# Paired score matmuls, channel-half state chunks and query copies on ScalarE in a fused Mamba and mixture-attention layer

## The diff under test

The two heads of a step are projected together: one matmul gives the queries of both (64 rows each), one their keys, with the transposed weights `wq_t` and `wk_t` in place of `m_qk`. The scores of a head then contract 64 rows, the first head on rows 0 to 63 and the second on rows 64 to 127, and their four matmuls alternate between the two; scores of both heads are issued at even slots, into three banks in turn. ScalarE copies queries and keys in place of VectorE. The state chunks run through all 16 states of channel half 0, then through those of half 1, so each chunk loads its own B and C rows; both halves use one bank Y, added to `y` in the middle of the body (step "half" at slot 19.5) and at the gate. The start of the kernel transposes Wq and Wk instead of multiplying them.

```diff
         d_skip = sb("d_skip", [P, HALF])
-        m_qk = sb("m_qk", [P, H, DM])
+        wq_t = sb("wq_t", [P, H // 2, P])
+        wk_t = sb("wk_t", [P, H // 2, P])
         wv_t = sb("wv_t", [P, NE * DH])
...
-        Y = [bank("Y0"), bank("Y1")]
-        S = [bank("S0"), bank("S1")]
+        Y = bank("Y")
+        S = [bank("S0"), bank("S1"), bank("S2")]
         Q, PT, O, X = bank("Q"), bank("PT"), bank("O"), bank("X")
...
             plan(t + 4.5 if c < NCH - 1 else 31.0, ("M1", "sum", c))
+        plan(19.5, ("M1", "half"))
         for e in ENGINES:
...
                 elif (stage, name) == ("M1", "chunk"):
-                    if a[0] % 2 == 0:
-                        g = a[0] // 2
-                        rows = bc_dram[k, 2 * g:2 * g + 2, :]
-                        if g == 0:
-
-                            sp.wait_ge(s_dtx.sem, s_dtx.at(k, 1))
-                        else:
-                            sp.wait_ge(s_bm.sem, s_bm.at(k, 2 * (g - 1)))
-                        sp.dma_start(Bb[:, g % 2], grow(rows, 0, P)).then_inc(s_bb[g % 2].sem, 16)
-                        rows = bc_dram[k, NS + 2 * g:NS + 2 * g + 2, :]
-                        sp.wait_ge(s_cm.sem, s_cm.at(k, 2 * (g - 1)))
-                        sp.dma_start(Cb[:, g % 2], grow(rows, 0, P)).then_inc(s_cb[g % 2].sem, 16)
+                    c = a[0]
+                    g = c % (NCH // 2)
+                    rows = bc_dram[k, 2 * g:2 * g + 2, :]
+                    if c == 0:
+
+                        sp.wait_ge(s_dtx.sem, s_dtx.at(k, 1))
+                    else:
+                        sp.wait_ge(s_bm.sem, s_bm.at(k, c - 1))
+                    sp.dma_start(Bb[:, c % 2], grow(rows, 0, P)).then_inc(s_bb[c % 2].sem, 16)
+                    rows = bc_dram[k, NS + 2 * g:NS + 2 * g + 2, :]
+                    sp.wait_ge(s_cm.sem, s_cm.at(k, c - 1))
+                    sp.dma_start(Cb[:, c % 2], grow(rows, 0, P)).then_inc(s_cb[c % 2].sem, 16)
                 elif (stage, name) == ("M2", "gate"):
...
                     c = a[0]
-                    m = c % 2
-                    if c < 2:
-                        pe.wait_ge(s_y1.sem, s_y1.at(k, m - 1))
+                    m, g = divmod(c, NCH // 2)
+                    if g == 0:
+                        pe.wait_ge(s_y1.sem, s_y1.at(k, m))
                     pe.wait_ge(s_cm.sem, s_cm.at(k, c + 1))
                     for j in range(2):
-                        last = nc.tensor.matmul(Y[m][:, :], ident, bx[:, c % 3, j, :], start=(c < 2 and j == 0),
-                                                stop=(c >= NCH - 2 and j == 1))
+                        last = nc.tensor.matmul(Y[:, :], ident, bx[:, c % 3, j, :], start=(g == 0 and j == 0),
+                                                stop=(g == NCH // 2 - 1 and j == 1))
                     last.then_inc(s_nr.sem, 1)
...
-                s, h = divmod(2 * n, H)
+                s, a = divmod(n, H // 2)
                 if n == 0:
                 pe.wait_ge(s_qs.sem, s_qs.at(k, n))
-                for j in range(2):
-                    last = nc.tensor.matmul(Q[:, j * L:(j + 1) * L], m_qk[:, h + j, :], hT2[:, s * L:(s + 1) * L],
+                for j, w in enumerate((wq_t, wk_t)):
+                    last = nc.tensor.matmul(Q[:, j * L:(j + 1) * L], w[:, a, :], hT2[:, s * L:(s + 1) * L],
                                             start=True, stop=True)
...
-            def scores(k, i):
-                s = i // H
-                pe.wait_ge(s_qs.sem, s_qs.at(k, i // 2 + 1))
-                pe.wait_ge(s_ex.sem, s_ex.at(k, i - 1))
+            def scores(k, n):
+
+                pe.wait_ge(s_qs.sem, s_qs.at(k, n + 1))
+                pe.wait_ge(s_ex.sem, s_ex.at(k, 2 * n - 1 if n else 0))
                 for it in range(2):
-                    last = nc.tensor.matmul(S[i % 2][:, it * L:(it + 1) * L], qs[:, i // 2 % 2, i % 2, it * P:(it + 1) * P],
-                                            hT2[:, s * L:(s + 1) * L], start=True, stop=True)
-                last.then_inc(s_sc.sem, 1)
+                    for e in range(2):
+                        rows = slice(e * DH, (e + 1) * DH)
+                        last = nc.tensor.matmul(S[(2 * n + e) % 3][:, it * L:(it + 1) * L], qs[rows, n % 2, 0, it * P:(it + 1) * P],
+                                                qs[rows, n % 2, 1, :], start=True, stop=True)
+                        if it:
+                            last.then_inc(s_sc.sem, 1)
...
                         turn_probs(k, i)
-                        if i + 2 < SLOTS:
-                            scores(k, i + 2)
+                        if i % 2 == 0 and i + 2 < SLOTS:
+                            scores(k, i // 2 + 1)
                     if follow and i == SLOTS - 1:
...
                             step(b, stage, *a)
-                if follow:
-                    scores(k + 1, 1)
                 if heads:
...
                     c = a[0]
-                    g, m = divmod(c, 2)
+                    m, g = divmod(c, NCH // 2)
                     if c == 0:
...
                 for it in range(2):
-                    last = nc.scalar.activation(Pm[:, i % 2, it, :], S[i % 2][:, it * L:(it + 1) * L], ACT.Exp,
+                    last = nc.scalar.activation(Pm[:, i % 2, it, :], S[i % 3][:, it * L:(it + 1) * L], ACT.Exp,
                                                 bias=nmax[:, i % 2, it:it + 1], accum_out=lsum[:, s, it, h:h + 1])
                 last.then_inc(s_ex.sem, 1)
+
+            def copy_q(k, n):
+                act.wait_ge(s_q.sem, s_q.at(k, n + 1))
+                act.wait_ge(s_sc.sem, s_sc.at(k, 2 * n - 2))
+                nc.scalar.activation(qs[:, n % 2, :, :].rearrange("p j t -> p (j t)"), Q[:, :], ACT.Copy).then_inc(s_qs.sem, 1)
...
                         copy_probs(k, i)
+                        if i % 2 == 0 and i + 4 < SLOTS:
+                            copy_q(k, i // 2 + 2)
                         if i and i % 4 == 0:
...
                             step(b + LAG[stage], stage, *a)
+                    if follow and i == SLOTS - 2:
+                        copy_q(k + 1, 0)
                 if follow:
...
                     copy_attn(k, 7)
+                if follow:
+                    copy_q(k + 1, 1)
...
                     c = a[0]
-                    g, m = divmod(c, 2)
+                    m = c // (NCH // 2)
                     if c == 0:
                         dve.wait_ge(s_dtx.sem, s_dtx.at(k, 1))
-                    dve.wait_ge(s_bb[g % 2].sem, s_bb[g % 2].at(k, 16 * (g // 2 + 1)))
+                    dve.wait_ge(s_bb[c % 2].sem, s_bb[c % 2].at(k, 16 * (c // 2 + 1)))
                     dve.wait_ge(s_nr.sem, s_nr.at(k, max(c - 2, 0)))
-                    nc.vector.tensor_tensor(bx[:, c % 3], grow(dtx[:, m, :], 1, 2), Bb[:, g % 2], ALU.mult).then_inc(s_bm.sem, 1)
+                    nc.vector.tensor_tensor(bx[:, c % 3], grow(dtx[:, m, :], 1, 2), Bb[:, c % 2], ALU.mult).then_inc(s_bm.sem, 1)
                     dve.wait_ge(s_dA.sem, s_dA.at(k, c + 1))
...
                     c = a[0]
-                    g = c // 2
                     dve.wait_ge(s_scan.sem, s_scan.at(k, c + 1))
-                    dve.wait_ge(s_cb[g % 2].sem, s_cb[g % 2].at(k, 16 * (g // 2 + 1)))
-                    nc.vector.tensor_tensor(bx[:, c % 3], bx[:, c % 3], Cb[:, g % 2], ALU.mult).then_inc(s_cm.sem, 1)
+                    dve.wait_ge(s_cb[c % 2].sem, s_cb[c % 2].at(k, 16 * (c // 2 + 1)))
+                    nc.vector.tensor_tensor(bx[:, c % 3], bx[:, c % 3], Cb[:, c % 2], ALU.mult).then_inc(s_cm.sem, 1)
+                elif (stage, name) == ("M1", "half"):
+                    dve.wait_ge(s_nr.sem, s_nr.at(k, NCH // 2))
+                    dve.wait_ge(s_y0.sem, s_y0.at(k, 2))
+                    nc.vector.tensor_tensor(y[:, 0, :], y[:, 0, :], Y[:, :], ALU.add).then_inc(s_y1.sem, 1)
                 elif (stage, name) == ("M2", "gate"):
                     dve.wait_ge(s_y0.sem, s_y0.at(k, 2))
-                    for m in range(HALF):
-                        nc.vector.tensor_tensor(y[:, m, :], y[:, m, :], Y[m][:, :], ALU.add).then_inc(s_y1.sem, 1)
+                    nc.vector.tensor_tensor(y[:, 1, :], y[:, 1, :], Y[:, :], ALU.add).then_inc(s_y1.sem, 1)
                     dve.wait_ge(s_y1.sem, s_y1.at(k, 2))
...
                 dve.wait_ge(s_hTn.sem, s_hTn.at(k, 2))
-                dve.wait_ge(s_sc.sem, s_sc.at(k, 0))
+                dve.wait_ge(s_q.sem, s_q.at(k, 0))
                 nc.vector.tensor_copy(hT2[:, :], hT2n[:, :]).then_inc(s_hT2.sem, 1)
...
-            def copy_q(k, n):
-                dve.wait_ge(s_q.sem, s_q.at(k, n + 1))
-                dve.wait_ge(s_sc.sem, s_sc.at(k, 2 * n - 2))
-                nc.vector.tensor_copy(qs[:, n % 2, :, :].rearrange("p j t -> p (j t)"), Q[:, :]).then_inc(s_qs.sem, 1)
-
             def row_max(k, i):
                 dve.wait_ge(s_ex.sem, s_ex.at(k, i - 1))
```

(26 more changed lines are left out.)

## What the kernel has to compute

```python
# Mamba: di = 256, n = 16, k = 4, rank 64
x_and_res = x @ W_in; xc, res = split
xs = silu(causal_conv(xc, conv_w) + conv_b)
dt = softplus((xs @ W_x)[:, :64] @ W_dt + b_dt)
dA = exp(dt * A); dBx = dt * B * xs            # per channel and state
h = dA_t * h + dBx_t;  y_t = sum_n h * C_t      # over 256 steps
out = ((y + xs * D) * silu(res)) @ W_out
# attention: H = 16 heads, DH = 64, E = 8 experts, top 2
q = einsum('btc,hdc->bhtd', x, Wq)
k = einsum('btc,hdc->bhtd', x, Wk)
v = einsum('bthe,bted->bhtd', mix_v, proj_v)    # mix_v: sigmoid of the top 2 gates
scores = einsum('bhid,bhjd->bhij', q * DH ** -0.5, k)
attn = softmax(scores) @ v
res = einsum('bthe,bthd,efd->bthf', mask_o, attn, Wo).sum(axis=2)
# layer: h = layernorm(x) * (1 + c) + s before each block; x = x + g * block(h)
```

## Where the time went without the edit

| | before |
|---|---|
| time, median of 3 runs | 1858.88 us (1858.63 to 1863.72) |
| profiled execution, its own time | 1856.66 us |
| its span | 1854.9 us |
| granted TensorE clock, mean | 0.886 |
| TensorE matmul busy | 1484.3 us, 80% |
| VectorE busy | 1386.4 us, 75% |
| ScalarE busy | 816.9 us, 44% |
| GpSimd busy | 209.5 us, 11% |
| chain that ended last | PE 40%, DVE 27%, issue 24%, POOL 4%, ACT 2%, DMA 1% |

### Its profile

The page is one execution under the profiler, slowest core; times in us unless marked ns, Lnnn a source line. Parts: engine busy times, 40 slices in busy tenths (PEclk is TensorE's granted clock), DMA queues, the critical chain, the costliest instruction groups (busy, mean ns, idle before and its releaser), DMA issues.

```text
span 1854.9 us, 24410 instructions
## 1 busy us (share of the span) xinstructions
PE 1484.3 (80%) x8187; PEld 1137.2 (61%) x8187; DVE 1386.4 (75%) x1536; ACT 816.9 (44%) x1998; POOL 209.5 (11%) x68
## 2 busy tenths in 40 slices
PE   3356566878988889788977889788987889889997
PEld 2022243657766766667755767557766777778886
DVE  0399978898779886998769877898769777733542
ACT  1323213534545445444554445444554344535553
POOL 0000040003010210102000210102000210121000
PEclk9868668879988989899998989899998989989997
DMA  3131211211020210212011210201111210000000
GB/s 66 42 107 50 96 62 44 71 43 63 27 64 25 82 46 19 74 38 67 24 37 57 70 57 19 64 38 67 35 34 58 76 46 16 7 8 8 1 8 11
DMA packets 45098, 84.76 MB, mean 46 GB/s; under 512 B 6320, under 2 KB 27040, under 8 KB 44960
## 3 DMA queue, kind: packets, MB, share of 16 engines
q1 hardware_dynamic: 44960, 83.02, 13.8%
HBM read 78.27 MB, written 4.73 MB: 45 GB/s over the span
## 4 chain that ended last, share of the span: by engine, by line
PE 40%; DVE 27%; issue 24%; POOL 4%; ACT 2%; DMA 1%; DVEq 1%; SPq 1%; POOLq 0%; ACTq 0%
PE S L556 7%; PE Y L481 7%; PE O L579 5%; PE X L516 5%; POOL bd L1113 4%; DVE bx L930 4%; PE PT L565 3%; PE Q L547 3%; DVE bx L941 3%; PE X L535 2%; PE X L526 2%; DVE qs L1057 2%; DVE v L1051 2%; DVE bx L934 2%; DVE nmax L1062 2%
## 5 line engine op out<-in xcount | busy, mean ns | idle before, releaser
L1062 DVE TENSOR_REDUCE nmax<-S 128x2 f32<-128x512 f32 x256 | 174.7, 683 | 242.6 <-PE S L556 228.0
L556 PE MATMUL S<-hT,qs 128*128 128x256 f32 x1024 | 288.2, 407 | 69.2 <-DVE qs L1057 68.4
L579 PEld LDWEIGHTS O<-v,PTs 128*128 128x128 f32 x2048 | 278.6, 200 | 84.7 <-issue 65.3
L481 PE MATMUL Y<-bx,cst 128*128 128x512 f32 x512 | 290.4, 697 | 41.5 <-DVE bx L941 41.5
L757 ACT ACTIVATE Pm<-S,nmax 128x256 f32<-128x256 f32 x512 | 236.9, 470 | 182.5 <-DVE nmax L1062 180.7
L934 DVE TENSOR_TENSOR_SCAN bx<-dA,bx 128x1024 f32<-128x1024 f32 x128 | 303.1, 2368 | 13.1
L579 PE MATMUL O<-v,PTs 128*128 128x64 f32 x2048 | 270.7, 277 | 15.6 <-DVE v L1051 15.5
L556 PEld LDWEIGHTS S<-hT,qs 128*128 128x128 f32 x1024 | 187.5, 203 | 95.2 <-DVE qs L1057 75.6
L694 ACT ACTIVATE dA<-dt,a_neg 128x510 f32<-128x510 f32 x256 | 169.7, 715 | 94.7 <-DVE bx L934 94.5
L481 PEld LDWEIGHTS Y<-bx,cst 128*128 128x128 f32 x512 | 109.5, 224 | 165.7 <-issue 125.3
L516 PE MATMUL X<-P,bd 128*128 128x64 f32 x1024 | 152.1, 313 | 61.8 <-POOL bd L1113 59.3
(11 more groups left out here) (124 smaller groups left out, 1637.9 us busy)
## 6 DMA issues: line engine op xcount, KB each, us to landing
Bb<-bc_rows SPq DMA_DIRECT2D x64, 512.0 KB, 3.7
Cb<-bc_rows SPq DMA_DIRECT2D x64, 512.0 KB, 4.0
xa<-in_L_attn_x SPq DMA_DIRECT2D x8, 256.0 KB, 4.3
xb<-in_L_attn_x SPq DMA_DIRECT2D x8, 256.0 KB, 2.9
x_rows<-x SPq DMA_DIRECT2D x8, 256.0 KB, 2.0
xr<-x_rows SPq DMA_DIRECT2D x16, 128.0 KB, 3.1
out_x<-ob SPq DMA_DIRECT2D x16, 128.0 KB, 1.9
ga<-gate_rows SPq DMA_DIRECT2D x8, 128.0 KB, 3.3
```

The lines of the kernel that those rows point to most:

```text
L481: last = nc.tensor.matmul(Y[m][:, :], ident, bx[:, c % 3, j, :], start=(c < 2 and j == 0), stop=(c >= NCH - 2 and j == 1))
L556: last = nc.tensor.matmul(S[i % 2][:, it * L:(it + 1) * L], qs[:, i // 2 % 2, i % 2, it * P:(it + 1) * P], hT2[:, s * L:(s + 1) * L], star ...
L579: last = nc.tensor.matmul(O[:, o:o + DH], PTs[:, i % 2, jt, it * P:(it + 1) * P], v[:, s, jt * H + h, :], start=(jt == 0), stop=(jt == 1))
L1062: nc.vector.tensor_reduce(nmax[:, i % 2, :], S[i % 2][:, :].rearrange("p (i j) -> p i j", i=2), AX.X, ALU.max, negate=True).then_inc(s_mx. ...
```

## Measured

The edit cost 1.5% of the run time.

The kernel became 1.5% slower: 1890.33 us against 1861.3 us for the kernel before, timed beside it, a ratio of 1.0154 (95% interval 1.0127 to 1.0181). 1787 us was forecast, with a chance of 0.88 for faster.

A forecast was written before the change was run, and what follows sets the result against it. TensorE and VectorE, handing work to each other, were taken to set the pace at 198.5 us a pair. Each loses 10 to 11 us, 9 counted as gained: 8 times 9 is 72, 1858.9 - 72 = 1787 us, range 1740 to 1838.

The forecast's parts named there:

- ScalarE's idle time holds the copies: Query copies moved from VectorE: about 601 ns each on ScalarE, 9.6 us a pair, fitting in its idle time.
- the way to the other side: Score matmuls don't overlap, ScalarE's in-order wait delays exponentials 1.5 us a copy: 13 us a pair more, about 1960 us; slower 0.08.
- the copies run earlier, so that the waits of score matmuls go: TensorE's score matmuls waited 68.4 us for query copies, 8.6 us a pair; much of that should go.
- The overlap of the score matmuls: On TensorE two heads' scores use different array rows: of 36 us a pair, partial overlap saves about 10 us.
- I count 9 us of it as gained: TensorE and VectorE each lose 10 to 11 us a pair; 9 us counted as gained, 72 us over 8.
- VectorE's term: VectorE loses the query copies, 16 a pair at 681 ns, 10.9 us a pair.
- both set the pace: TensorE (167.42 of 200 us busy) and VectorE (163.77) hand work to each other and set a pair's 198.5 us.
- doubled loads have room and the step in mid body costs little: Loads of B and C raise DMA share from 0.15 to some 0.25, with room; the single bank's mid-pair meeting costs little.

## Afterwards

### Why the prediction was wrong

**The main cause.** The query and key copies moved to ScalarE stand there in the slot (the 32nd part of a body, with one head's work) in which TensorE computes their projection, behind up to three other groups of matmuls. ScalarE, in order, waited 391.3 us for them, and the copies of TensorE's results (banks X and PT) behind it came late to TensorE: its gaps ended by ScalarE rose from 69.7 to 172.3 us in all. With the copy on ScalarE one slot later the kernel took 1854.5 us, with the copy back on VectorE 1843.4 us, against 1890.3 us as changed and 1861.3 us before. So some 36 of the 46.9 us between ScalarE and VectorE are this waiting. Whether the other 11 us are the copies' own time on ScalarE stays open: with the later copy TensorE still waited 31.4 us for copied probabilities (17.0 us with the copy on VectorE) and 42.0 us for the step in mid body, which adds the first half's state sums to `y` (7.7 us). The loss is not all gaps either. Between the profiled executions of the changed kernel and of the one with the copy on VectorE lie 44 us; TensorE's idle time is 18 us of it, and 26 us are longer busy time on the same matmuls, more of which took over one and a half times their median (12% of the attend matmuls, probabilities times values, against 9%). Why more of them were slow is not shown.

**That ScalarE's idle time holds the copies: the step that failed.** The prediction put the copies on ScalarE at nothing. It was busy 93.45 of 200 us, and 9.6 us a pair of sequences do fit by length. But much of its idle time is waiting for TensorE, in an order that TensorE's next work depends on. Against the kernel in which the copy stands on VectorE and is cut to 32 of 512 columns (1809.2 us), the copies on ScalarE cost 81 us, 10 us a pair, by this estimate; against the full copy on VectorE 46.9 us, 6 us a pair. The prediction did name this mechanism as the way to the other side, together with score matmuls that don't overlap, and priced it at 1.5 us a copy, 24 us a pair, 13 us net of what VectorE saves, with a chance of 0.08 for slower. The mechanism came true, at under half that price, and the score matmuls did overlap. The wait in front of a copy was 391.3 / 128 = 3.1 us; how much of it would have been idle time anyway isn't shown. The question to put to the trace of before was where TensorE stands when ScalarE gets there: a projection was issued behind the state sums (1.7 us) and the attend matmuls (0.8 us).

**That the copies run earlier, so that the waits of score matmuls go: right, and worthless by itself.** They fell from 68.4 to 17.5 us in the changed kernel, which was slower; with the copy on VectorE they were 66.1 us in a kernel that was faster. TensorE's gaps moved from one releaser to another.

**The overlap of the score matmuls, reckoned at 10 us a pair: right, in size too.** The group's busy time fell by 288.2 - 166.4 = 121.8 us, 15 us a pair, but the ends of a group overlap with the matmuls before and behind it, and that time counts for both groups. From the first score matmul to the start of the next group, at the higher clock, it was 0.87 us for one head before and is 1.06 us for two heads, so two heads save 0.67 us and a pair of sequences 10.7 us. With the end of the last one, eight instructions for two heads take 1.14 us, where four for one head took 1.03 us. The Trainium skill says in "TensorE: Matmul & The Clock Gate", section "Part 3: Packing small matmuls — row/col tiling", that matmuls on different row groups run at the same time, and the trace agrees in part: 1.06 us for two heads lies between the 0.87 us of one and the 1.73 us of two in a row.

**"I count 9 us of it as gained", of 10 to 11 us a pair that both engines lose: wrong even without ScalarE's wait.** With the copy on VectorE the paired scores and the new chunk order saved 18 us, 2 us a pair. TensorE's busy time fell by only 38 us, 1484.3 to 1446.4, and its idle time rose by 26 us. The groups other than the scores, with almost the same work, took 41 us longer together, the state sums 301.0 us for 290.4 and the attend matmuls 286.7 us for 270.7. The median of one stayed the same (592 and 275 ns), but more of them took over one and a half times as long: 23% of the state sums for 20%, 9% of the attend matmuls for 4%. The mean granted clock went from 0.886 to 0.857. So the saved work was paid back in part at the lower of the two levels of the clock (1.2 for 2.4 GHz); that the gaps left by the shorter work lowered it is argued, not shown. VectorE's term was too high as well: with its copies cut by 64 us on top of that, 34 us were gained. Even these two together, 1809.2 us without any query copy on ScalarE, do not reach 1787 us: 52 us in place of 72.

**That TensorE and VectorE "both set the pace": incomplete.** GpSimd, busy 11%, was left out. Cutting its 4 us operations, which spread the weights of the experts over larger tiles, to an eighth of their elements brought the kernel with the copy on VectorE from 1843.4 to 1718.0 us, more than all else tried (part of the attention's values is left out then, and what the cut saves in the kernel before isn't known).

**That doubled loads have room and the step in mid body costs little: right for the changed kernel.** The DMA share rose to 0.25 as reckoned, and with the chunk order undone the kernel took 1890.3 us, the same. But with the copy one slot later on ScalarE, TensorE waited 42.0 us for the step in mid body, 5.7 us in six of the eight pairs. So its price depends on the order of the rest.

### What to carry to other kernels

Before work is moved to an engine with idle time, ask at which place in its program it will stand, what it waits for there and who waits for what stands behind it: a copy placed in the slot of its producer cost 36 us more than the same copy a slot later. A wait that vanishes from one line is no gain until the sum of the gaps of the engine that sets the end has fallen. And an engine with an 11% share can matter more than any of the busy ones, if its few long operations hold up two others. The busy time of one group of matmuls isn't what it is worth either: where groups overlap at their ends, read from the start of one to the start of the next.

### What the runs showed of the hardware

VectorE's products of the state chunks, with two inputs in SBUF, stand still while one of GpSimd's long operations runs. The timeline of the changed kernel, VectorE and then GpSimd:

```profile
1046.08 4.09 DVE L946 TENSOR_TENSOR bx<-dtx,Bb 128x1024 f32<-128x1024 f32 x1
1050.27 2.29 DVE L950 TENSOR_TENSOR_SCAN bx<-dA,bx 128x1024 f32<-128x1024 f32 x1
```

```profile
1044.73 4.37 POOL L1122 TENSOR_TENSOR bd<-mixT,cst 128x2048 f32<-128x2048 f32 x1 [57.81 <-DVE mixT L1024]
```

The product, 1.22 us at the median, begins inside GpSimd's operation and ends 1.07 us behind the end of it at 1049.10 us. In the changed kernel 26 products over B and C were stretched so (before 7), by some 78 us; with GpSimd's operations cut the longest over B took 1.64 us. The 17 row maxima out of PSUM that began inside such an operation kept about the 0.68 us of the others. The Trainium skill states in "SBUF — State Buffer", section "SBUF: two separate sides", that the two engines share a port pair which one holds for a whole instruction; the trace agrees, with 4.09 us for a product of 1.22 us.

Going over to matmuls on 64 rows leaves a small gap in the weight loads: their idle time in front of the scores that nothing ended was 3.0 us, 4 times, before, and 33.9 us, 119 times, after.

```profile
L561 PEld LDWEIGHTS S<-qs x1024: 182/187/335, 327.4 to 1852.2; 64*128 64x128 f32 x171
L561 PE MATMUL S<-qs x1024: 376/376/792, 327.4 to 1852.4; 64*128 64x256 f32 x171
its engine sat idle before it (us, times) until:
  issue: 33.9, 119
```

Half of these gaps are 0.17 us or less, the longest 2.8 us. The matmuls themselves, which still had work in flight, show none, so what the change of rows costs isn't shown. The Trainium skill says in "TensorEngine Tiling (Array Packing)", section "Key Properties", that changing the tiling mode drains TensorE; the trace agrees in so far as the 0.17 us are there.

At the lower clock the same matmuls take nearly twice as long. In the changed kernel the granted clock was 1.00 from 1740 to 1753 us. TensorE then stood still for 2.91 us, until 1753.77 us:

```profile
1753.77 1.85 PE L585 MATMUL O<-v,PTs 128*128 128x64 f32 x8 [2.91 <-DVE v L1069]
...
1756.40 2.08 PE L561 MATMUL S<-qs 64*128 64x256 f32 x8
```

The attend matmuls take 1.85 us for 1.00 and the scores 2.08 us for 1.14; from 1757 to 1762 us the granted clock was 0.50, the lower level.
